# Expert layers of a mixture with the first product cut into 128 + 64 input rows, six PSUM banks, three sets of weights and written-out expert loops

## The edit

- The 192 input rows are cut into 128 + 64 instead of 96 + 96. A hidden block takes one product over all 128 rows of the array and one over 64 rows; the 64-row weights and activations of even blocks lie on partitions 0 to 63 and those of odd blocks on 64 to 127. ScalarE copies the last 64 columns of each row once more (`double`), so that the transposition yields them on both halves.
- Blocks are taken in pairs: two whole-row products, then the two half-row ones. All six blocks have a PSUM bank of their own. The up products of a step all come first, then `turn`, then all the down products, into one bank, row tile by row tile.
- There are three sets of expert weights. The first two are loaded early by SyncE; ScalarE issues the loads of expert e + 2 when expert e starts and the last result of the expert before has been taken from PSUM.
- The loop over the experts is written out in each engine's program, eight times instead of twice inside a loop of four. The loop over an expert's steps stays.

```diff
+R = D - P
 REG = STEP + B * S
-ROW = D + 2
+AT = 2
+ROW = AT + D
...
+        e_sizes = (H + H // 2, HC * D, HC, D)
         e_at = [[h_ * sum(e_sizes) + sum(e_sizes[:i]) for i in range(5)] for h_ in range(2)]
         e_w1, e_w2, e_b1, e_b2 = ([arena[:, e_at[h_][i]:e_at[h_][i + 1]] for h_ in range(2)] for i in range(4))
...
-        ex = kq[0][:].rearrange("p j r n -> p (j r n)")[:, 0:NT * ROW].rearrange("p (t w) -> p t w", w=ROW)
+        ex = kq[0][:].rearrange("p j r n -> p (j r n)")[:, 0:NT * (ROW + R)].rearrange("p (t w) -> p t w", w=ROW + R)
         eT, ey = xT[0], y[0]
+        e_w1.append(kq[1][:].rearrange("p j r n -> p (j r n)")[:, 0:e_sizes[0]])
+        for at, x in ((0, e_w2), (1, e_b1), (2, e_b2)):
+            x.append(early[1][:, sum(e_sizes[1:1 + at]):sum(e_sizes[1:2 + at])])
...
             eng.wait_ge(ranked, 1)
-            with eng.Fori(0, NE // 2) as pair:
-                for par in range(2):
-                    e = pair * 2 + par
-                    count = eng.value_load(steps_of[0:1, bass.ds(e, 1)], min_val=1, max_val=B * S // STEP)
-                    before = eng.value_load(steps_of[0:1, bass.ds(e + NE, 1)], min_val=0, max_val=MAX_STEPS - 1)
-                    if first is not None:
-                        first(par, e, before)
-                    with eng.Fori(0, count) as t:
-                        body(par, e, t, before + t)
+            for e in range(NE):
+                count = eng.value_load(steps_of[0:1, e:e + 1], min_val=1, max_val=B * S // STEP)
+                before = eng.value_load(steps_of[0:1, e + NE:e + NE + 1], min_val=0, max_val=MAX_STEPS - 1)
+                if first is not None:
+                    first(e, before)
+                with eng.Fori(0, count) as t:
+                    body(e, t, before + t)
...
+        def hidden(k):
+            return (heads[:, k, 0:STEP] if k < 4 else ring[:, 2 * k - 7, 0:STEP])
...
+        def load_expert(eng, e):
+            for to, name in ((e_b1[e % 3], "e_b1"), (e_b2[e % 3], "e_b2"), (e_w1[e % 3], "e_w1"), (e_w2[e % 3], "e_w2")):
+                eng.dma_start(to, A[name][e]).then_inc(e_loaded[e % 3], 16)
...
+            sp.wait_ge(fold_cp, len(factors))
+            load_expert(sp, 0)
+            load_expert(sp, 1)
             for s in SLOTS:
                 sp.wait_ge(scattered[s], 64 * (B // 2))
...
+            def find_rows(e, g):
+                first_row[e] = sp.value_load(steps_of[0:1, e + 2 * NE:e + 2 * NE + 1], min_val=0, max_val=NE * REG - STEP)
+            def load_rows(e, t, g):
                 sp.wait_ge(xT_ready, g + 1)
-                row = nc.s_assert_within(first_row[par] + t * STEP, 0, NE * REG - STEP, skip_runtime_bounds_check_because=(
+                row = nc.s_assert_within(first_row[e] + t * STEP, 0, NE * REG - STEP, skip_runtime_bounds_check_because=(
                     "an expert's steps end at the last row of its region and begin at the idle rows at the earliest"))
-                sp.dma_start(ex, dram_x[bass.ds(row, STEP), :].rearrange("(t p) w -> p t w", p=P)).then_inc(x_loaded, 16)
+                sp.dma_start(ex[:, :, 0:ROW], dram_x[bass.ds(row, STEP), :].rearrange("(t p) w -> p t w", p=P)).then_inc(x_loaded, 16)
...
             def turn():
-                for c in range(2):
-                    for t in range(NT):
-                        last = nc.tensor.transpose(ring[0:C, 2, c * S + t * P:c * S + (t + 1) * P],
-                                                   ex[:, t, c * C:(c + 1) * C], ident)
+                for t in range(NT):
+                    nc.tensor.transpose(ring[:, 2, t * P:(t + 1) * P], ex[:, t, AT:AT + P], ident)
+                for t in range(NT):
+                    last = nc.tensor.transpose(ring[:, 2, S + t * P:S + (t + 1) * P], ex[:, t, AT + P:AT + P + 2 * R], ident)
                 last.then_inc(x_turned, 1)
 
-            pe.wait_ge(x_loaded, 16)
+            pe.wait_ge(x_doubled, 1)
             turn()
             pe.sem_inc(y_psum, 1)
 
-            def weights(par, e, g):
-                pe.wait_ge(e_loaded, e * 64 + 64)
+            def weights(e, g):
+                pe.wait_ge(e_loaded[e % 3], e // 3 * 64 + 64)
                 pe.sem_inc(pe_passed, 1)
 
-            def step(par, e, t, g):
-                def up(k):
-                    w = e_w1[par][0:C, :].rearrange("p (c n) -> p c n", c=2)
-                    for c in range(2):
-                        last = nc.tensor.matmul(heads[:, k % 4, 0:STEP], w[:, c, k * P:(k + 1) * P], eT[0:C, c, :],
-                                                start=(c == 0), stop=(c == 1))
-                    last.then_inc(h_psum, 1)
-                def down(k):
-                    pe.wait_ge(h_ready, g * HC + (k + 1))
-                    w = e_w2[par].rearrange("p (c n) -> p c n", c=HC)
-                    for t_ in range(NT):
-                        last = nc.tensor.matmul(ring[:, t_, 0:D], eh[:, k, t_ * P:(t_ + 1) * P], w[:, k, :],
+            def step(e, t, g):
+                w1 = e_w1[e % 3]
+                w2 = e_w2[e % 3].rearrange("p (c n) -> p c n", c=HC)
+                pe.wait_ge(xT_ready, g + 2)
+                for pair in range(0, HC, 2):
+                    for k in (pair, pair + 1):
+                        nc.tensor.matmul(hidden(k), w1[:, k * P:(k + 1) * P], eT[:, 0, :], start=True, stop=False)
+                    for k in (pair, pair + 1):
+                        half = slice(k % 2 * R, k % 2 * R + R)
+                        nc.tensor.matmul(hidden(k), w1[half, H + k // 2 * P:H + (k // 2 + 1) * P], eT[half, 1, :],
+                                         start=False, stop=True).then_inc(h_psum, 1)
+                pe.wait_ge(x_doubled, g + 2)
+                turn()
+                pe.wait_ge(y_ready, g + 1)
+                for t_ in range(NT):
+                    for k in range(HC):
+                        if t_ == 0:
+                            pe.wait_ge(h_ready, g * HC + (k + 1))
+                        last = nc.tensor.matmul(ring[:, 0, t_ * D:(t_ + 1) * D], eh[:, k, t_ * P:(t_ + 1) * P], w2[:, k, :],
                                                 start=(k == 0), stop=(k == HC - 1))
-                    return last
-                pe.wait_ge(xT_ready, g + 2)
-                up(0)
-                for k in range(1, HC):
-                    up(k)
-                    if k == 1:
-                        pe.wait_ge(y_ready, g + 1)
-                    if k == HC - 1:
-                        pe.wait_ge(x_loaded, g * 16 + 32)
-                        turn()
-                    down(k - 1)
-                down(HC - 1).then_inc(y_psum, 1)
+                last.then_inc(y_psum, 1)
 
             each_step(pe, step, weights)
...
+            def double(g):
+                act.wait_ge(x_loaded, g * 16 + 16)
+                nc.scalar.copy(ex[:, :, ROW:ROW + R], ex[:, :, AT + P:ROW]).then_inc(x_doubled, 1)
+            def weights(e, g):
+                if e + 2 < NE:
+                    act.wait_ge(y_ready, g + 1)
+                    load_expert(act, e + 2)
+                act.wait_ge(e_loaded[e % 3], e // 3 * 64 + 64)
+            def step(e, t, g):
+                double(g + 1)
                 for k in range(HC):
                     act.wait_ge(h_psum, g * HC + (k + 1))
-                    nc.scalar.activation(eh[:, k, :], heads[:, k % 4, 0:STEP], ACT.Gelu,
-                                         bias=e_b1[par][:, k:k + 1]).then_inc(h_ready, 1)
+                    nc.scalar.activation(eh[:, k, :], hidden(k), ACT.Gelu, bias=e_b1[e % 3][:, k:k + 1]).then_inc(h_ready, 1)
+            double(0)
             each_step(act, step, weights)
 
...
-            def load_expert(e, par):
-                for dst, name in ((e_w1[par][0:C, :], "e_w1"), (e_w2[par], "e_w2"), (e_b1[par], "e_b1"), (e_b2[par], "e_b2")):
-                    nc.gpsimd.dma_start(dst, A[name][bass.ds(e, 1), :, :].rearrange("e p n -> p (e n)")).then_inc(e_loaded, 16)
             gather(0)
             gather(1)
...
-            def next_weights(par, e, g):
-                pool.wait_ge(y_psum, g + 1)
-                pool.sem_inc(pool_passed, 1)
-                load_expert((e + 1) % NE, 1 - par)
...
             def spread(g):
 
                 dve.wait_ge(x_turned, g + 1)
-                nc.vector.tensor_copy(goes[:], ex[:, :, D:ROW])
+                nc.vector.tensor_copy(goes[:], ex[:, :, 0:AT])
                 for c in range(2):
-                    last = nc.vector.tensor_scalar(eT[0:C, c, :], ring[0:C, 2, c * S:(c + 1) * S], affine[:, c, 2:3],
-                                                   affine[:, c, 3:4], ALU.mult, ALU.add)
+                    last = nc.vector.tensor_scalar(eT[:, c, :], ring[:, 2, c * S:(c + 1) * S], e_affine[:, c, 0:1],
+                                                   e_affine[:, c, 1:2], ALU.mult, ALU.add)
                 last.then_inc(xT_ready, 1)
...
+            def weights(e, g):
```

(89 more changed lines are left out.)

## What the kernel has to compute

```python
def _moe_mlp(xn, gate_w, w1, b1, w2, b2):
    T = xn.shape[0]
    logits = xn @ gate_w
    top_logits, top_idx = jax.lax.top_k(logits, TOP_K)
    top_gates = jax.nn.softmax(top_logits, axis=-1)
    gates = jnp.zeros((T, EXPERTS), xn.dtype).at[jnp.arange(T)[:, None], top_idx].set(top_gates)
    h = jax.nn.gelu(jnp.einsum('td,edh->teh', xn, w1) + b1, approximate=False)
    y = jnp.einsum('teh,ehd->ted', h, w2) + b2
    return jnp.einsum('ted,te->td', y, gates)
```

## Where the time went without the edit

| what | value |
|---|---|
| median of 3 runs | 1290.03 us (1288.6 to 1291.12) |
| the profiled execution's own time | 1288.37 us |
| its span in the trace | 1286.4 us |
| TensorE matmuls busy | 1126.7 us, 88% |
| TensorE weight loads busy | 942.0 us, 73% |
| VectorE busy | 660.0 us, 51% |
| ScalarE busy | 466.8 us, 36% |
| GpSimd busy | 291.4 us, 23% |
| chain of waits that ended last | TensorE 73%, VectorE 16%, DMA 4% |
| of it, up products (line 617) | 15% |
| of it, down products (line 625) | 11% |
| mean granted TensorE clock | 0.933 of full speed |

### One profiled run, no edit

One profiled execution on the slowest core, in us unless ns is written; L12 is line 12 of the kernel. 1 busy time (PEld: TensorE's weight loads), 2 busy tenths in 40 slices (PEclk: granted clock), 3 DMA queues, 4 the chain that ended last, 5 costly groups with the idle time before them and its releaser, 6 DMA issues.

```text
span 1286.4 us, 21299 instructions
## 1 busy us (share of the span) xinstructions
PE 1126.7 (88%) x7536; PEld 942.0 (73%) x7537; DVE 660.0 (51%) x2041; ACT 466.8 (36%) x865; POOL 291.4 (23%) x329
## 2 busy tenths in 40 slices
PE   5578899999999999999999989639899998999980
PEld 4467678778778777777877866428788887988870
DVE  2254676767767777677677775521122111122116
ACT  0233454453544444445345343203344232223320
POOL 2111023123213313213312220131212213112210
PEclk9688999999999999999999998859899999999995
DMA  9100000000000000000000000011311213112318
GB/s 307 34 7 7 1 7 20 1 20 20 10 11 20 13 8 19 19 2 20 19 1 14 14 7 7 13 54 54 111 37 45 81 37 114 40 37 68 94 35 294
DMA packets 35516, 55.36 MB, mean 43 GB/s; under 512 B 5394, under 2 KB 29412, under 8 KB 35444
## 3 DMA queue, kind: packets, MB, share of 16 engines
q0 software_dynamic: 11184, 28.32, 7.1%
q1 hardware_dynamic: 19908, 19.78, 5.3%
q10 hardware_dynamic: 4352, 6.29, 1.4%
HBM read 36.01 MB, written 18.37 MB: 42 GB/s over the span
## 4 chain that ended last, share of the span: by engine, by line
PE 73%; DVE 16%; DMA 4%; issue 4%; ACT 2%; SPq 1%; POOL 1%; DVEq 0%; POOLq 0%; ACTq 0%
PE heads L617 15%; PE ring L625 11%; PE ring L470 8%; PE ring L331 7%; PE ring L339 6%; PE heads L506 5%; DVE mb L1063 3%; PE heads L498 3%; PE ring L568 2%; PE ring L375 2%; PE ring L323 2%; PE ring L391 2%; PE ring L438 2%; PE ring L513 1%; PE ring L601 1%
## 5 line engine op out<-in xcount | busy, mean ns | idle before, releaser
L617 PE MATMUL heads<-xT,arena 96*128 96x256 f32 x888 | 231.7, 390 | 15.6 <-DMA arena<-in_e_b 8.2
L750 ACT ACTIVATE prob<-heads,arena 128x256 f32<-128x256 f32 x222 | 105.3, 474 | 258.0 <-PE heads L617 258.0
L617 PEld LDWEIGHTS heads<-xT,arena 96*128 96x128 f32 x888 | 165.1, 194 | 39.5 <-issue 16.2
L796 POOL TENSOR_TENSOR sm<-sm,const 128x2 f32<-128x2 f32 (+2 forms) x64 | 56.1, 877 | 534.2 <-DVE sm L930 335.4
L625 PE MATMUL ring<-arena,prob 128*128 128x192 f32 x888 | 177.0, 328 | 0.0
L625 PEld LDWEIGHTS ring<-arena,prob 128*128 128x128 f32 x888 | 151.9, 191 | 10.0
L1149 DVE COPY goes<-kq 128x4 f32<-128x4 f32 x38 | 6.5, 170 | 290.6 <-PE ring L601 290.6
L849 POOL DMA_INDIRECT expert_results<-y,goes_to x74 | 71.6, 968 | 269.4 <-DVE goes_to L1172 253.8
L1063 DVE TENSOR_REDUCE mb<-heads 128x4 f32<-128x1024 f32 x96 | 113.1, 1220 | 16.0 <-PE heads L498 16.0
L729 ACT ACTIVATE prob<-heads 128x1024 f32<-128x1024 f32 x96 | 93.0, 1021 | 38.6 <-PE heads L506 38.3
L470 PE MATMUL ring<-xT,w_qk 128*128 128x256 f32 x384 | 101.8, 419 | 1.1 <-ACT xT L657 1.1
(11 more groups left out here) (219 smaller groups left out, 1874.5 us busy)
## 6 DMA issues: line engine op xcount, KB each, us to landing
arena<-in_e_w POOLq DMA_DIRECT2D x18, 576.0 KB, 5.4
kq<-expert_rows SPq DMA_DIRECT2D x38, 194.0 KB, 2.5
early<-expert_results ACTq DMA_DIRECT2D x8, 384.0 KB, 6.3
kq<-expert_results ACTq DMA_DIRECT2D x8, 384.0 KB, 6.6
expert_rows<-idle SPq DMA_DIRECT2D x8, 194.0 KB, 9.3
expert_results<-y,goes_to POOLq DMA_INDIRECT x74, 2.3
expert_rows<-x,slots POOLq DMA_INDIRECT x64, 2.5
const<-in_const SPq DMA_DIRECT2D x1, 988.0 KB, 11.0
```

Of the source, the lines that this page charges most:

```text
L617: last = nc.tensor.matmul(heads[:, k % 4, 0:STEP], w[:, c, k * P:(k + 1) * P], eT[0:C, c, :], start=(c == 0), stop=(c == 1))
L750: nc.scalar.activation(eh[:, k, :], heads[:, k % 4, 0:STEP], ACT.Gelu, bias=e_b1[par][:, k:k + 1]).then_inc(h_ready, 1)
```

## A guess before measuring

TensorE was taken to bound the expert loop. 1290 us less 44 for steps, less 14 for weight waits, plus 3 of costs gave 1235 us, between 1218 and 1255.

## On the chip

New time over old: 0.9748, so faster.

The changed kernel takes 1257.18 us (median of 4 runs, 1256.21 to 1258.86) against 1289.81 us; the ratio is 0.9748, with a 95% interval of 0.9731 to 0.9765. That is 32.6 us less.

The account below looks back on a forecast made before the run.

Parts of the forecast that it names:

- The size of the up products: Expert step on TensorE: half-row pairs overlap, four records in 0.45 to 0.6 us, so up takes 4.0 to 4.4 instead of 5.2 us.
- the 1.15 us of the scores: Attention scores before the change: 16 records on four quarters take 1.15 us with the tail, against 3.4 us one after another.
- The 0.2 us between steps: Between expert steps: GELU no longer alternates with down products and next rows are turned earlier, so 0.2 us should go.
- The weights' waits: Third weight set ends two waits for expert weights, 8.2 us, plus 3 us more each for records behind: 14 us together.
- New code at each expert: Cost of about 3 us: new code at eight experts, ScalarE's copy before the first step, its waiting and load issues before GELUs.
- ordinary steps: Expert loop: a step saves about 1.2 us, over 37 steps 44 us.

## Review

### Why the direction was right and the size was not

The kernel became faster by 32.6 us, 1289.8 to 1257.2, where 55 us had been forecast. The main cause of the outcome has two parts. First, 19.5 us are the changes of expert, which cost up to 4.3 us each before, with slow steps behind two of them, and cost nothing after. Secondly, 12.6 us are the ordinary step, 9.73 us before and 9.37 us after; the split into 128 + 64 rows, meant for 1.0 us of it, gave 0.15 us, because every passage of TensorE between whole-row and half-row products costs 0.20 us and the pair order makes six in a step.

**The size of the up products was the step that failed.** The prediction took 0.45 to 0.6 us for the four half-row records of a pair, 0.215 us a record for the whole-row ones, and 4.0 to 4.4 us for all of up. Measured were 0.63 us, 0.265 us (1.06 for four) and 4.97 us. That two half-row products run side by side was right: with both on the same 64 rows a step took 10.65 us instead of 9.37, so the overlap is worth 1.28 us, just what six intervals of 0.215 us are. What was left out is the way in and out. With all six whole-row products first and all six half-row ones behind them, four of the six passages in a step went, the step fell from 9.37 to 8.57 us and the kernel to 1229.9 us, ratio 0.9528 (0.9497 to 0.956). Six passages at 0.20 us are 1.2 us, and they took nearly all of the 1.28 us back. The evidence had been there in the trace of the kernel before. The 16 records of attention scores on quarter rows take 1.07 us from their start to that of the next records (507.23 to 508.30), and four intervals of 0.215 us are 0.86: 0.21 us more, half a passage at each end. The weight load behind them shows the same pause as after the change:

```profile
508.30 0.30 PEld L461 LDWEIGHTS ring<-vv,sr 128*128 128x128 f32 x2 [0.33 <-issue]
```

The prediction read the 1.15 us of the scores as a rate within a group, with a tail, and left out what stands at the group's ends.

TensorEngine Tiling (Array Packing) of the Trainium skill says under Tiling Modes that a change of the mode, and not just of the tile, drains the TensorE. This case's traces agree: the weight loads pause 0.33 us at each such passage, and a step has six of these pauses in the changed kernel and two with the products grouped. Passing between 96-row and 128-row products shows nothing of the kind: before, the up and down products alternated at 0.87 and 0.65 us for four records, and with the same products grouped, all 24 up records and then all 24 down records, they ran at 0.86 and 0.65 us for four.

**The 0.2 us between steps was right.** With 96 + 96 rows and the step's new order (all up products, then the transposition of the next rows, then all down products) the step is 9.52 us instead of 9.73. Before, the first weight load of a step waited for VectorE to copy the transposed rows; in the new order this copy runs beside the down products and the wait is gone:

```profile
878.24 1.59 PEld L617 LDWEIGHTS heads<-xT,arena 96*128 96x128 f32 x8 [0.22 <-DVE xT L1151]
```

**The weights' waits were sized about right and given the wrong cause.** Forecast were 14 us, by the third set of weights. The two waits (8.2 us) and the slow steps behind them made steps of 14.0, 12.83, 13.77 and 11.41 us, 13.1 us above four ordinary ones. But with two sets of weights the changed kernel took 1258.1 us and had no wait either. What counts is that the loads go out 0.9 us into the step, from ScalarE, and not 6.4 us into it, from GpSimd behind its scatter: with this alone, in the kernel before, the waits for weights were gone too. That alone does not pay: this kernel took 1290.5 us, ratio 1.0005 (0.9985 to 1.0024), since the first down product then waited for its GELU at seven changes of expert, 5.9 us, of which 2.6 us go to three loads of ScalarE's activation table, and the sequencer's cost at the changes of expert stayed. In the changed kernel all up products stand between the loads and the first need of a GELU, and no such wait is left.

**New code at each expert was counted as a cost and was a gain.** The prediction put 3 us against the change for the written-out loops, the row copy and ScalarE's issuing; nothing of it shows. It missed that 6.4 us were to be had: five changes of expert without a wait for weights cost 1.1 to 1.5 us each. TensorE's sequencer needed 2.2 to 2.3 us there to end one loop, read the next expert's two numbers and enter the next loop, and when it began on that, the last of the products left began 0.6 to 0.85 us later. Written out alone, in the kernel before, the sequencer needed 1.8 us and the cost fell to 0.8 us (steps of 10.55 and 10.50 us), with a time ratio of 0.9987 (0.9969 to 1.0005). The remainder goes with the new order: there the last wait for a GELU stands ahead of the last product of the first row tile, with the six products of the second tile behind it, so products for 2.9 us are left when the sequencer begins, and it is through 1.0 us before TensorE needs it. The traces show this at all seven changes, with 128 + 64 rows and with 96 + 96; the order of the down products alone was not tried.

In sum: 44 us forecast for ordinary steps, 12.6 measured; 14 us for the weights, 13.1 measured; 3 us of cost forecast at the changes of expert, a gain of 6.4 measured. 32 instead of 55.

### What to carry to other kernels

- Two half-row fp32 products on separate rows and banks do run side by side, but each passage between whole-row and half-row products costs 0.20 us here, about one product record. Group products of one shape: one there-and-back a step instead of three was worth 27 us of 1257.
- A TensorE that reads 100% busy may still be losing time: look at the idle time ahead of the weight loads and at start-to-start intervals, not at busy shares. Here the whole step read as busy and six passages took 1.2 of its 9.37 us.
- At the border of loops, leave work behind the last wait of the engine that bounds the kernel, and put the issue of loads where a buffer of work covers it. An edit that takes away one wait alone can be worth nothing, as the loads by ScalarE in the old order were.

### What the runs showed of the hardware that was not expected

- The passage between 128-row and 64-row products costs 0.20 us each way: the interval at it is 0.31 instead of 0.22 us, and the one behind it 0.32 instead of 0.22. In the trace of the kernel before, attention scores on 32 rows show the same: at the passage to them 0.20 us instead of 0.11 between the starts, and behind it 0.32 instead of 0.22. 96-row and 128-row products mix without it.
- Four DMA issues on ScalarE's queue hold that engine for 1.8 us (0.83 + 0.94), which is about four GELUs of 128 x 256 (0.47 us each).
- A load of ScalarE's activation table takes 1.28 us. It cost TensorE nothing in the kernel before and 0.87 us each time where the issues stood ahead of it.
- The code written out for each of the eight experts costs nothing that the trace shows: the changes of expert after are 0.02 us longer than ordinary steps.
